# Own rows loaded and normalised first, in a layout of their own, with the other rows in a second chain

## The edit

The core's own rows are loaded first, as a tensor of their own, into the buffer that the result accumulates in, and the 64-row blocks of the others are loaded behind the FFN weights. Layer norm runs in two halves, own tiles (0 to 3) and then the others (4 to 7). The first two turns write own rows packed (xq), the last two write the others with a stride (xT). Experts, "up" and the first queries read xq, and the four transfers from SBUF to SBUF now go the other way, from xq into xT; keys and values of head 0 wait for them. Down weights, mask, the second head's weights and the output weights are issued behind these transfers. The 20 transposes without use after the statistics go.

```diff
 PROLOGUE = [
-    ("norm", 0, 0, None), ("scale", 0, 3, "dve"), ... ("split", 0, 0, "pool"), ... ("xturn", 0, 0, 6), ("xturn", 0, 1, 5), ... ("xturn", 0, 2, 1),
-    ("xturn", 0, 3, 7), ("v", 0, 0, 4), ("qk", 0, 0, 5), ("qk", 0, 1, 3), ("up", 0, 0, 1), ("split", 5, 2, "dve"), ("split", 4, 0, "dve"),
...
+    ("split", 4, 0, "pool"), ("norm", 0, 0, None), ("scale", 0, 0, "dve"), ("scale", 0, 1, "dve"), ("scale", 0, 2, "dve"),
+    ("split", 5, 0, "dve"), ("scale", 0, 3, "act"), ("xturn", 0, 0, 6), ("xturn", 0, 1, 4), ("split", 5, 1, "pool"), ("norm", 0, 1, None),
+    ("expert", 0, 0, 7), ("split", 0, 0, "pool"), ("split", 5, 2, "pool"), ("split", 5, 3, "pool"), ("expert", 0, 1, 5), ("up", 0, 0, 4),
+    ("up", 0, 1, 6), ("expert", 0, 2, 1), ("scale", 0, 6, "act"), ("hid", 0, 0, None), ("scale", 0, 7, "act"), ("scale", 0, 4, "act"),
+    ("expert", 0, 3, 3), ("hid", 0, 1, None), ("scale", 0, 5, "dve"), ("up", 0, 2, 5), ("up", 0, 3, 7), ("xturn", 0, 2, 3),
+    ("xturn", 0, 3, 1), ("split", 2, 0, "pool"), ("qk", 0, 2, 4), ("qk", 0, 0, 5), ("qk", 0, 1, 6), ("v", 0, 0, 1), ("hid", 0, 2, None),
...
-        xin = sb("xin_or_acc_y", [P, NT, D])
+        acc_y = sb("acc_y", [P, NT, D])
+        raw = [w_raw[:, a, :] for a in (0, 2, 1, 3)]
+        others = w_raw[:, 2:4, :].rearrange("p a (b d) -> p (a b) d", b=2)
...
-            sp.dma_start(xin[:, :, :], x).then_inc(s_x, 16)
-            sp.dma_start(w_raw[:, PART_V, :], w[0, PART_V]).then_inc(s_first[PART_V], 16)
-            sp.dma_start(w_raw[:, 0, :], w[0, 0]).then_inc(s_first[0], 16)
+            sp.dma_start(acc, x_own).then_inc(s_own, 16)
+            sp.dma_start(eg_raw, eg_w).then_inc(s_eg, 16)
             sp.dma_start(prob[:, 0:KT * INTER], up_w).then_inc(s_upraw, 16)
-            sp.dma_start(eg_raw, eg_w).then_inc(s_eg, 16)
-            sp.dma_start(w_raw[:, 1, :], w[0, 1]).then_inc(s_first[1], 16)
+            for a in range(2):
+                rest = x[BLOCK:P].rearrange("p (t a) d -> p a t d", a=2)[:, a]
+                sp.dma_start(others[a * BLOCK:(a + 1) * BLOCK], rest).then_inc(s_others, 16)
+            sp.dma_start(raw[0], w[0, 0]).then_inc(s_first[0], 16)
+            sp.dma_start(raw[PART_V], w[0, PART_V]).then_inc(s_first[PART_V], 16)
+
+            sp.wait_ge(s_xtlo, 2)
+            for dst, src in ((xT_hi, xq_hi), (xT_lo, xq_lo)):
+                for k in range(KT):
+                    own = dst[:, k, :].rearrange("p (u o j) -> p u o j", o=2, j=BLOCK)[:, :, 0, :]
+                    sp.dma_start(own.bitcast(F32), src[:, k, :].rearrange("p (u j) -> p u j", j=BLOCK).bitcast(F32)).then_inc(s_xq, 16)
+            sp.wait_ge(s_xt, 4)
+            sp.dma_start(raw[1], w[0, 1]).then_inc(s_first[1], 16)
             sp.dma_start(down_raw, down_w).then_inc(s_downraw, 16)
...
-            pe.wait_ge(s_moments, 1)
-            for _ in range(WARM_AGAIN):
-                pe.transpose(bank(0, 0, P), ident[:, :], ident[:, :])
...
                 elif kind == "qk":
-                    if n == 0:
-                        pe.wait_ge(s_xtlo, QT if i else QT // 2)
+                    if n == 0 and i < 2:
+                        pe.wait_ge(s_xq, 16 * 2 * KT)
+                        pe.wait_ge(s_xtlo, 3 + i)
+                    elif n == 0:
+                        pe.wait_ge(s_xtlo, 2)
...
                 elif kind == "expert":
-                    pe.wait_ge(s_xq, 16 * 2 * KT)
+                    pe.wait_ge(s_xtlo, i // 2 + 1)
...
             for kind, n, i, where in STEPS:
                 if kind == "norm":
-                    dve.wait_ge(s_x, 16)
-                    for t in range(NT):
-                        statistics(xin[:, t, :], t)
-                    take_moments(0, NT)
-                    dve.wait_ge(s_moments, 1)
-                    deviations(dve, link, slice(0, NT)).then_inc(s_rstd, 1)
+                    dve.wait_ge((s_own, s_others)[i], 16 * (i + 1))
+                    for t in range(i * QT, i * QT + QT):
+                        statistics(x_tile(t), t)
+                    take_moments(i * QT, i * QT + QT)
+                    dve.wait_ge(s_moments, i + 1)
+                    deviations_by_dve(dve, link, i)
```

More of the change, by code:

```diff
@@ L36 @@
 LAST_BANK = 0
+SMALL_BANK = 2
 TAIL = NT - 2
@@ new lines @@
+    ("xturn", 0, 3, 1), ("split", 2, 0, "pool"), ("qk", 0, 2, 4), ("qk", 0, 0, 5), ("qk", 0, 1, 6), ("v", 0, 0, 1), ("hid", 0, 2, None),
+    ("hid", 0, 3, None), ("up", 1, 0, 7), ("up", 1, 1, 3), ("scores", 0, 0, None), ("scores", 0, 1, None), ("split", 6, 0, "pool"),
+    ("v", 0, 1, 7), ("v", 0, 2, 4), ("exp", 0, 0, None), ("exp", 0, 1, None), ("v", 0, 3, 6), ("scores", 0, 2, None),
+    ("scores", 0, 3, None), ("flip", 0, 0, None), ("flip", 0, 1, None), ("exp", 0, 2, None), ("split", 1, 0, "pool"), ("exp", 0, 3, None),
@@ new lines @@
+    ("flip", 0, 2, None), ("down", 0, 0, 6), ("down", 0, 1, 7), ("weights", 1, 0, None), ("hid", 1, 0, None), ("hid", 1, 1, None),
+    ("flip", 0, 3, None), ("up", 1, 2, 1), ("up", 1, 3, 6), ("hid", 1, 2, None), ("hid", 1, 3, None), ("qk", 1, 0, 7), ("qk", 1, 1, 5),
+    ("qk", 1, 2, 6), ("down", 1, 2, 7), ("scores", 1, 0, None), ("scores", 1, 1, None), ("beta", 0, 0, None), ("exp", 1, 0, None),
+    ("exp", 1, 1, None), ("flip", 1, 0, None), ("qk", 2, 0, 6), ("part", 0, 0, None), ("weights", 1, 1, None), ("scores", 1, 2, None),
@@ new lines @@
+    ("scores", 1, 3, None), ("exp", 1, 2, None), ("exp", 1, 3, None), ("qk", 2, 1, 6), ("qk", 2, 2, 4), ("flip", 1, 1, None),
+    ("flip", 1, 2, None), ("part", 0, 1, None), ("down", 1, 3, 1), ("scores", 2, 0, None), ("scores", 2, 1, None), ("part", 0, 2, None),
+    ("part", 0, 3, None), ("part", 0, 4, None), ("flip", 1, 3, None), ("flip", 2, 0, None), ("exp", 2, 0, None), ("pv", 0, 0, None),
+    ("exp", 2, 1, None), ("qk", 3, 0, 4), ("flip", 2, 1, None), ("pv", 0, 1, None), ("weights", 2, 0, None), ("pv", 0, 2, None),
@@ L85 @@
+    ("qk", 3, 1, 3), ("qk", 3, 2, 5), ("scores", 2, 2, None), ("scores", 2, 3, None), ("part", 0, 5, None), ("weights", 1, 2, None),
+    ("exp", 2, 2, None), ("exp", 2, 3, None), ("flip", 2, 2, None), ("flip", 2, 3, None), ("pv", 0, 3, None), ("fin", 0, 0, None),
 ]
@@ L180, in layer_kernel @@
         blocks0, blocks1 = sb("blocks0_or_down_raw", [P, SEEN]), sb("blocks1_or_relu", [P, SEEN])
-        w_raw = sb("w_raw", [P, 4, 512])
+        w_raw = sb("w_raw_or_others", [P, 4, 512])
         w_hi, w_lo = (sb(f"w_{h}", [P, 4, 512], F32R) for h in ("hi", "lo"))
@@ L190, in layer_kernel @@
         down_raw, eg_raw = blocks0[:, 0:IT * D], v_tail[:, :, :].rearrange("p a b -> p (a b)")[:, 0:KT * GW]
[L191 to L192 removed]
+        acc_y = sb("acc_y", [P, NT, D])
+        acc, y = acc_y[:, 0:QT, :], acc_y[:, QT:NT, :]
+        raw = [w_raw[:, a, :] for a in (0, 2, 1, 3)]
+        others = w_raw[:, 2:4, :].rearrange("p a (b d) -> p (a b) d", b=2)
         gb = sb("gamma_beta", [P, 2, D])
@@ L198, in layer_kernel @@
         rstd, shifted, halved, tmp, tmp2 = (sb(n, [P, NT]) for n in ("rstd", "shifted_variance", "negated_half_of_it", "tmp", "tmp2"))
-        offset = sb("negated_mean_by_rstd", [P, NT])
+        guess, offset = sb("guess", [P, NT]), sb("negated_mean_by_rstd", [P, NT])
         top8, top2 = sb("top8", [P, QT, 8]), sb("top2", [P, QT])
@@ L206, in bank @@
             return ps[:, b * BANK + lo:b * BANK + lo + n]
-        s_x = sem("x_loaded")
+        s_own, s_others = sem("x_own_loaded"), sem("x_others_loaded")
         s_eg, s_upraw, s_downraw = sem("eg_loaded"), sem("up_loaded"), sem("down_loaded")
-        s_mask, s_gb, s_acc_x, s_out = sem("mask_loaded"), sem("gamma_beta_loaded"), sem("x_own_loaded"), sem("out_stored")
+        s_mask, s_gb, s_out = sem("mask_loaded"), sem("gamma_beta_loaded"), sem("out_stored")
         s_first = [sem(f"first_weights_loaded{i}") for i in range(4)]
@@ L220, in layer_kernel @@
         s_uplo_pool = sem("up_split_by_pool")
-        s_xn, s_xn_act, s_xt, s_xthi, s_xtlo, s_xq = (sem(n) for n in ("xn_made", "xn_made_by_act", "x_turned", "xT_hi_made", "xT_lo_made", "xq_moved"))
+        s_xn, s_xn_act, s_xt, s_xthi, s_xtlo, s_xq = (sem(n) for n in ("xn_made", "xn_made_by_act", "x_turned", "xT_hi_made", "xT_lo_made", "own_moved"))
         s_ex, s_exread = sem("expert_done"), sem("expert_read")
@@ L276, in up_cols, with x_out @@
             return t[:, :, i * 2 * P:(i + 1) * 2 * P]
+        def x_out(i, parts):
+            if i < 2:
+                return parts[0][:, :, i * 2 * P:(i + 1) * 2 * P].rearrange("p k (u j) -> p k u j", j=BLOCK)
+            cols = slice((i - 2) * 4 * P, (i - 1) * 4 * P)
+            return parts[1][:, :, cols].rearrange("p k (u o j) -> p k u o j", o=2, j=BLOCK)[:, :, :, 1, :]
         def v_out(p, u, parts):
@@ L293, in lo_count, with x_tile, xn_tile @@
             return sum(lo_by_pool(h, k) == lo_by_pool(n, kt) for h in range(n + 1) for k in range(TAIL) if (h, k) <= (n, kt))
+        def x_tile(t):
+            return acc[:, t, :] if t < QT else others[:, t - QT, :]
```

(79 more changed lines are left out.)

9 lines of the change are left out of this document (1 added, 8 removed).

## What the kernel has to compute

```python
xn = layernorm(x)
attn = concat_heads(softmax(causal(q @ k.T * 128 ** -0.5)) @ v) @ Wo      # q, k, v = xn @ Wq, xn @ Wk, xn @ Wv
h = square(relu(xn @ up_w))
y = h @ down_w + (xn @ expert_weight) * top2(xn @ gate_w).sum()
out = x + attn + (y - mean(y)) * rsqrt(var(y) + 1e-5) * gamma + beta
```

## The kernel as it stood

| what | value |
|---|---|
| time, median of 3 | 299.5 us |
| the profiled execution's own time | 300.77 us |
| its span, slowest core | 298.5 us |
| TensorE (PE) busy | 289.3 us, 97% |
| VectorE (DVE) busy | 217.3 us, 73% |
| ScalarE (ACT) busy | 185.6 us, 62% |
| GpSimd (POOL) busy | 165.2 us, 55% |
| chain that ended last, by engine | PE 92%, DVE 3%, DMA 2%, issue 1% |
| all cores' spans | 295.7 to 298.5 us |

### Its profile

One profiled execution on the slowest core, in us unless ns is written; L12 is line 12 of the kernel. 1 busy time (PEld: TensorE's weight loads), 2 busy tenths in 40 slices (PEclk: granted clock), 3 DMA queues, 4 the chain that ended last, 5 costly groups with the idle time before them and its releaser, 6 DMA issues.

```text
span 298.5 us, 5470 instructions; the slowest of 8 cores (295.7 to 298.5 us)
## 1 busy us (share of the span) xinstructions
PE 289.3 (97%) x1832; PEld 263.2 (88%) x1832; DVE 217.3 (73%) x477; ACT 185.6 (62%) x383; POOL 165.2 (55%) x180
## 2 busy tenths in 40 slices
PE   7797999999999999999999999999999999999995
PEld 7696999888998989898989898989898989898994
DVE  1965453768788779778978787868786868586784
ACT  2465543656685857575757585758475857676751
POOL 1057452675786868457754866395729471747010
PEclk9999799999999999999999999999999999999999
DMA  7997100073655365436452735273625361516101
GB/s 225 282 235 182 48 0 0 14 198 92 146 161 136 95 153 128 122 88 160 112 136 70 176 96 153 51 170 99 159 57 142 69 162 39 133 34 166 35 3 70
DMA packets 27643, 34.32 MB, mean 115 GB/s; under 512 B 8672, under 2 KB 24416, under 8 KB 27232
## 3 DMA queue, kind: packets, MB, share of 16 engines
q1 hardware_dynamic: 25376, 26.63, 32.9%
q0 software_dynamic: 2240, 7.34, 10.8%
HBM read 12.72 MB, written 0.52 MB: 44 GB/s over the span
## 4 chain that ended last, share of the span: by engine, by line
PE 92%; DVE 3%; DMA 2%; issue 1%; POOL 0%; ACT 0%; DVEq 0%
PE ps L461 89%; PE ps L593 2%; DMA xin_or_acc_y<-x 2%; DVE stats L729 1%; PE ps L559 1%; DVE xin_or_acc_y L750 1%; POOL up_or_pT L399 0%; DVE moments L735 0%; ACT up_or_pT L614 0%; DVE xT_lo L765 0%; DVE w_lo L761 0%; DVE xin_or_acc_y L861 0%; DVEq L152 0%; DVE rstd L321 0%; PE ps L563 0%
## 5 line engine op out<-in xcount | busy, mean ns | idle before, releaser
L399 POOL TENSOR_TENSOR up_or_pT<-xq_eg_or_moved,up_or_pT 128x512 fp32r<-128x512 f32 (+2 forms) x42 | 41.8, 1019 | 35.1 <-ACT up_or_pT L614 35.0
L690 ACT ACTIVATE prob_or_up_raw<-ps,neg_max 128x256 f32<-128x256 f32 (+1 forms) x64 | 50.7, 792 | 16.7 <-DVE neg_max L818 16.7
L818 DVE CUSTOM_DVE_ANT_0 ps<-ps,mask 128x256 f32<-128x256 f32 (+1 forms) x64 | 52.4, 835 | 5.3 <-PE ps L461 4.2
L399 POOL TENSOR_TENSOR w_lo<-w_raw,w_hi 128x512 fp32r<-128x512 f32 x31 | 40.1, 1295 | 28.0 <-ACT w_hi L614 27.9
L399 POOL TENSOR_TENSOR up_or_pT<-down_or_moved,up_or_pT 128x512 fp32r<-128x512 f32 (+2 forms) x42 | 42.1, 1016 | 17.5 <-ACT up_or_pT L614 17.4
L614 ACT ACTIVATE qk_hi<-ps 128x512 fp32r<-128x512 f32 x48 | 28.6, 598 | 26.3 <-PE ps L461 25.1
L773 DVE TENSOR_TENSOR qk_lo<-ps,qk_hi 128x512 fp32r<-128x512 f32 x32 | 22.1, 690 | 27.4 <-ACT qk_hi L614 27.4
L461 PE MATMUL ps<-xT_hi,w_hi 128*128 128x512 f32 x96 | 38.0, 396 | 0.0
L461 PE MATMUL ps<-xT_hi,w_lo 128*128 128x512 f32 x96 | 37.8, 394 | 0.0
L461 PE MATMUL ps<-xT_lo,w_hi 128*128 128x512 f32 x96 | 37.7, 393 | 0.0
L461 PE MATMUL ps<-w_lo,xT_hi 128*128 128x256 f32 x128 | 37.5, 293 | 0.1
(11 more groups left out here) (113 smaller groups left out, 652.9 us busy)
## 6 DMA issues: line engine op xcount, KB each, us to landing
xq_eg_or_moved<-blocks_or_down_raw SPq DMA_DIRECT2D x128, 80.0 KB, 2.5
down_or_moved<-blocks_or_relu SPq DMA_DIRECT2D x112, 80.0 KB, 2.1
w_raw<-w POOLq DMA_DIRECT2D x28, 256.0 KB, 3.8
xin_or_acc_y<-x SPq DMA_DIRECT2D x1, 1024.0 KB, 5.4
w_raw<-w SPq DMA_DIRECT2D x4, 256.0 KB, 9.0
prob_or_up_raw<-up_w SPq DMA_DIRECT2D x1, 1024.0 KB, 10.2
blocks_or_down_raw<-down_w SPq DMA_DIRECT2D x1, 1024.0 KB, 14.3
xq_eg_or_moved<-xT_hi SPq DMA_DIRECT2D x2, 256.0 KB, 7.3
```

The source lines that it names most:

```text
L399: return pool.tensor_tensor(dst, raw, high.bitcast(F32), ALU.subtract)
L690: act.activation(prob_at(i), sc_cols(i), ACT.Exp, bias=neg_max[:, at:at + 1], scale=-1.0, accum_out=prob_sum[:, at:at + 1]).then_inc(s_exp, 1)
L818: dve.tensor_tensor_reduce(out=sc_cols(i), in0=sc_cols(i), in1=mask[:, S - 2 * P * (i + 1):S], scale=1.0, scalar=MASKED, op0=ALU.add, op1= ...
```

## Expected

TensorE, busy 97% of the span, bounds the kernel. 299.5 - 6.3 (start 4.2, pause 2.15) + 0.9 (turns) + 1.5 (short waits) = 295.6, taken as 295.3 us for part of the clock; range 293.0 to 298.2 us.

## Timing with the edit

Change in run time: +1.8%.

The changed kernel takes 304.89 us (median of 4 runs, 304.24 to 305.51), the kernel before 299.41 us in the same comparison. The ratio is 1.0181, with a 95% interval of 1.0162 to 1.0200: 5.5 us slower. Forecast were 295.3 us and a gain. In some executions of a program on all eight cores, the kernel before included, the cores of one die show a lower granted clock and the time is 5 to 11% longer; every median given here leaves such executions out.

A forecast was written before the change was run, and what follows sets the result against it.

The forecast's parts named there:

- Own rows start 4.2 us sooner: Kernel start: shorter load, half the statistics and fewer scales bring the first expert to about 10.8 us, 4.2 us sooner.
- TensorE has roughly 10 us of own-row work to cover both: After the start: own-row matmuls cover VectorE's second statistics chain (about 3.7 us) and keys' wait for copied-back rows.
- The pause of 2.15 us ahead of the first expert goes: TensorE at 26.53 us: experts no longer wait for packing transfers, so the 2.15 us pause goes.
- 0.9 us for two turns between useful matmuls: TensorE, after the start: two turns now stand between useful matmuls and give back about 0.9 us.
- Short waits of 1.5 us in exchange: Around the second statistics chain and the keys' wait for own rows copied back: short waits give back 1.5 us.
- The clock: From 30 to 40 us: a clock of 0.84 cost about 1.6 us; may go or reappear elsewhere, not counted.
- The strongest way to the other side: Copy back and queued weights land late; TensorE waits 5 us or more before keys and "down", clock low: about 301 us.

## Review

### Why the prediction was wrong

**What set the outcome.** The kernel became 5.5 us slower mainly because the new order of steps holds head 1 behind head 0. ScalarE, in order, waits for head 0's moved blocks with head 1's last exponentials behind that wait, VectorE's last transpose of head 1 stands behind work of head 2, and SyncE issues head 1's 16 transfers from 73.06 us instead of 70.47 us, though head 0's were issued 6.5 us sooner. TensorE then waits 3.0 us near 86 us (0.2 us before, on the same core) and runs the next stretch at a lower clock (0.66 from 90 to 95 us). With only head 1's transposes put ahead of head 0's parts, the rest of the change kept, the kernel took 300.45 us instead of 304.89 us, 1.0007 of the kernel before (0.9984 to 1.0030); this order is called "head 1 put right" below. The pause was then 0.5 us (1.0 us at most on any core) and the clock 1.00. That is 4.4 of the 5.5 us by the medians; by the ratios to the kernel before, 1.81% fell to 0.07%, which is nearly all of it.

One more sign lies in the trace of the changed kernel itself. Core 0 pauses there for only 1.2 us and keeps a clock of 1.00 behind it; its span is 297.4 us, against 300.3 to 302.4 us of the other seven. Core 4 started its first expert as early (13.25 us, core 0 13.40 us) and issued head 1's moves from the same 71.3 us, but its issue took 0.6 us longer and its last move 1.2 us longer to land; it paused 3.0 us and spans 300.8 us.

**Own rows start 4.2 us sooner: this step failed.** The prediction took 2 us from the shorter load, 1.7 us from half the statistics and 0.5 us from fewer scales, and read only the chain of transfers and VectorE for it. These sizes were sound: the load took 4.2 us instead of 6.2 us on the mean of the cores (4.5 instead of 5.4 us on the slowest), and the statistics 1.41 us instead of 2.72 us. But the scale of the last own tile is ScalarE's, and in ScalarE's list it stands behind the split of the up weights, which land at 12.53 us. The first useful matmul came at 14.94 us instead of 14.97 us on the slowest core, 0.0 of 4.2 us; on the mean of the cores at 13.8 instead of 15.9 us, and on none at the forecast 10.8 us. With the own scale and the own turns put ahead of that split it came at 10.9 to 11.8 us on six of the eight cores.

**"TensorE has roughly 10 us of own-row work to cover both": this step failed too.** One kernel took both chains out from behind the queues, with head 1 put right and TensorE's waits filled with transposes without use. Its first expert ran at 12.2 to 13.0 us, and TensorE stopped for 2.2 to 4.4 us after two groups of up, because VectorE reads the experts' banks after the second statistics. It took 301.8 us; the kernel that also had head 1 put right and its waits filled, but the changed kernel's order at the start, took 299.8 us. The own-row work was there; VectorE, busy 4.62 of 5 us, could not clear its results. Some 1.4 us of that busy time is one scale drawn out to 1.82 us beside GpSimd's splits, so how much of the wait another place for these splits would save stays open. Where the experts were read first instead, the second statistics began at 15.0 to 19.6 us rather than 13.8 to 15.7 us and the kernel took 307.07 us. So none of the orders tried turned the earlier start into time: even with head 1 put right its moves began at 69.4 us on the mean of the cores, against 68.7 us before, and in no run earlier than that.

**The pause of 2.15 us ahead of the first expert goes: right.** The experts wait for no transfer any more, and no pause stands there. But only two of the eight cores had paused so long; the others paused 0 to 1.4 us and had less to win.

**0.9 us for two turns between useful matmuls: right.** The two later turns, of the other rows, take 0.87 us at 25.51 us.

**Short waits of 1.5 us in exchange: too small.** The waits were 2.8 and 1.6 us ahead of the own turns (before, 0.9 us ahead of the second run of transposes without use and 0.6 us ahead of the turns) and 3.0 us near 86 us, a place that the term was not meant for.

**The clock: counted as nothing or a small gain, and it was a cost.** The prediction saw 1.6 us lost at a clock of 0.84 from 30 to 40 us before. That place is at 1.00 after, but from 15 to 20 us it is 0.62, worth 5 x 0.38 = 1.9 us, and from 90 to 95 us 0.66, worth 1.7 us. The 20 transposes that the change removed were not weighed. With 36 put into TensorE's early waits the clock was 1.00 from 10 to 20 us and the time 302.52 us, 2.4 us less. Part of that is a shorter late pause, on seven of the eight cores. On top of head 1 put right the same filling gave only 0.6 us (299.8 against 300.45 us), within the intervals, so the two costs don't add up. The Trainium skill (TensorE: Matmul & The Clock Gate, What's actually happening) says that the throttled clock is the default and that activity releases it; the traces agree, with 0.62 behind 4.4 us of waits and 1.00 when they were filled.

**The strongest way to the other side: the right sign, by another road.** The prediction named a late copy back of own rows, waits of 5 us ahead of keys and at "down", and low clocks: 301 us. TensorE has no wait ahead of the keys or at "down" in the slowest core's trace. The four transfers were issued in 3.3 us from 15.80 us, where their counterparts before took 8.1 us. What came instead was a wait and a low clock 60 us later, in a part of the list that the diff rewrites as well and that the prediction never read.

The sum for the slowest core, from its rows: before, a pause of 2.15 us and 1.6 us of low clock; after, 0.9 us of turns, 3.0 us of new late wait and 1.9 + 1.7 us of low clock. That is 3.7 us more, with the same start, and the spans differ by 3.9 us (298.5 and 302.4 us). The medians differ by 5.5 us, for the most part since the traced execution of the kernel before was a long one (300.77 us against its median of 299.41 us) and that of the changed kernel a short one (304.24 us against 304.89 us). The 1.6 us of low clock before are not typical either: core 0 has the same pause, 2.10 us, in the same trace and a clock of 1.00 throughout.

### What to carry to other kernels

When a list of steps orders several engines, read a moved step in every engine's queue: the first matmul hung on ScalarE's step ahead of it, not on the load that was made shorter. In a kernel bound by TensorE at 97%, look for the first place behind the change where another chain (here 16 issues per head) is close to the matmuls' pace; a head that was late by 2.6 us there (3.0 us on the mean of the cores) cost 4.4 us. An earlier start is worth only what the engine that frees the results, and the chain that feeds the next heads, can follow. Read a gain on more than the slowest core: the pause of 2.15 us stood on two of eight, and the start moved by 0.0 us on one and 3.7 us on another.

### What the runs showed of the hardware

A pause can cost more than its length, and its length alone doesn't say whether it will. The changed kernel's core 3 waited 3.0 us and then ran 5 us at a granted clock of 0.66, 1.7 us on top; core 7 waited 2.8 us at the same place and kept 1.00. In the kernel before, core 3 paused 2.15 us at 26.53 us and ran the next full stretch (30 to 35 us) at 0.67, while core 0 paused 2.10 us at 26.60 us and kept 1.00.

An instruction of VectorE on 4 columns can take over 1 us. In the changed kernel's trace on core 1 the shifted variance, 0.16 us on core 3, took 1.15 us and ended at 7.46 us, when GpSimd's split of the expert weights had just ended (7.44 us). VectorE:

```profile
6.24 0.17 DVE L354 TENSOR_SCALAR ps<-moments 128x4 f32<-128x4 f32 x1
6.31 1.15 DVE L355 TENSOR_SCALAR shifted_variance<-moments 128x4 f32<-128x4 f32 x1
7.50 0.17 DVE L356 TENSOR_SCALAR guess<-shifted_variance 128x4 int32<-128x4 int32 x1
```

GpSimd on the same core:

```profile
6.12 1.32 POOL L436 TENSOR_TENSOR xq_eg_or_moved<-v_tail_or_eg_raw,xq_eg_or_moved 128x528 fp32r<-128x528 f32 x1 [3.97 <-ACT xq_eg_or_moved L654]
```

The neighbour that writes to PSUM stayed at 0.17 us beside the same split. Cores 2, 5 and 7 show the same (1.32, 1.15 and 1.08 us, each ending within 0.03 us behind GpSimd's split); on the other four the split began only after the instruction had ended, and it took 0.16 us. A scale of 128x256 behaves alike: 0.41 us alone, 1.82 us beside two of GpSimd's splits in the kernel with both chains out of the queues. The Trainium skill (SBUF — State Buffer, Who interferes with whom) says that a `tensor_scalar` from SBUF to SBUF may take the port pair that VectorE shares with GpSimd, and that whoever comes second is blocked until the other's instruction has ended. These traces agree; no run here moved either instruction to test it.
